# Two expert layers: three instruction blocks merged into one, and a bias added to x earlier

## What was changed

Routing, block phase and combining of a layer become functions that are called one after the other by each engine inside one instruction block. Their buffers are cut out of one arena in shared memory, and the waits that the block ends stood for are semaphores: SyncE waits for the scatters and pads before it loads rows, and for the last stores into z before it loads z. The pad tile shrinks from 15 to 4 blocks, is stored in rounds, and VectorE moves its row numbers on between rounds; layer 0 stores 8 + 8 pad blocks in place of 15 + 8. The biases are stored once, apart from the packed weights. In combining GpSimd multiplies by ln_g alone; VectorE adds ln_b to x, chunk by chunk, in blocks 4 to 11 of the block phase.

```diff
+PADS = 4
+EXTRA = 2 * PADS
+PAD_ROUNDS = ((EXTRA + E) // PADS - 1, E // PADS - 1)
...
-            moe_route(nc, k, layer, t)
-        moe_blocks(nc, k, layer, t)
-        moe_combine(nc, k, layer, t)
+        t.arena, t.rounded = sb("arena", [P, ARENA]), sb("rounded", [P, ARENA_R], FP32R)
...
+        route, ffn, join = moe_route(nc, k, layer, t, ctx), moe_blocks(nc, k, layer, t), moe_combine(nc, k, layer, t, ctx)
+        with nc.Block() as block:
+            @block.sync
+            def _(sp):
+                route.sync(sp)
+                ffn.sync(sp)
+                join.sync(sp)
...
+            @block.gpsimd
+            def _(pool):
+                route.gpsimd(pool)
+                ffn.gpsimd(pool)
+                join.gpsimd(pool)
...
# routing, SyncE
+        def fill(i, block):
+            if i >= PADS:
+                sp.wait_ge(m.pad_moved, PAD_ROUNDS[0] * layer + i // PADS)
+            sp.dma_start(block.rearrange("(p t) d -> p t d", p=P), pad[:, i % PADS, :, :]).then_inc(m.padded[i % PADS], 16)
...
+                if e in (1, E - 1):
+                    first = 0 if e == 1 else PADS
+                    for i in range(first, first + PADS):
...
+                        fill(i, m.xg[at:at + CW, :])
...
+        sp.wait_ge(m.tab_ready, 2 * (layer + 1))
+        for e in range(PADS):
+            fill_after(extra + e, e)
...
+        for b in range(WBUFS):
+            load_block_weights(m, t, sp, b)
+        for e in range(PADS, E):
+            fill_after(extra + e, e)
+        for j in range(PADS):
+            sp.wait_ge(m.padded[j], 16 * (PAD_ROUNDS[0] + 1 if layer == 0 else sum(PAD_ROUNDS) + 2))
+        sp.wait_ge(m.scattered, 16 * TOP * TILES * (layer + 1))
# routing, VectorE
+        def next_pads(r):
+
+            done = r + (PAD_ROUNDS[0] + 1) * layer
+            for j in range(PADS):
+                dve.wait_ge(m.padded[j], 16 * done)
+            ids = pad[:, :, :, D].bitcast(INT32)
+            nc.vector.tensor_scalar(ids, ids, PADS * CW, None, ALU.add).then_inc(m.pad_moved, 1)
...
+            if layer == 0:
+                weight_lo(c)
+                if c in (4, CHUNKS - 1):
+                    next_pads(1 if c == 4 else 2)
+        tables()
+        gates()
+        next_pads(PAD_ROUNDS[layer])
...
# block phase, PE and VectorE
+        pe.wait_ge(m.gates_ready, layer + 1)
+        if layer == 0:
+            pe.wait_ge(k.ssm.dve_set, SETUP_STEPS)
+        turn_in(0)
...
+        def shifted(c):
+
+            tiles = k.x[:, CT * c:CT * c + CT, :]
+            nc.vector.tensor_tensor(tiles, tiles, m.ln_b[:, :].unsqueeze(1).broadcast_to([P, CT, D]), ALU.add).then_inc(m.shift_done, 1)
...
+                if f == AT_OUT and AT_SHIFT <= b < AT_SHIFT + CHUNKS:
+                    shifted(b - AT_SHIFT)
...
# block phase, GpSimd
-                for b in range(NB - OBUFS, NB):
-                    pool.wait_ge(m.returned[b % OBUFS], CT * loaded(b, OBUFS))
# combining, SyncE
+        for b in range(NB - OBUFS, NB):
+            sp.wait_ge(m.returned[b % OBUFS], 16 * CT * (layer * len(range(b % OBUFS, NB, OBUFS)) + b // OBUFS + 1))
# combining, GpSimd
-                    ch.link(nc.gpsimd.tensor_tensor(yb[:, c % 2, :, :], y[:, c % 2, :, :],
-                                                    m.ln_g[:, :].unsqueeze(1).broadcast_to(over), ALU.mult))
-                    nc.gpsimd.tensor_tensor(yb[:, c % 2, :, :], yb[:, c % 2, :, :],
-                                            m.ln_b[:, :].unsqueeze(1).broadcast_to(over), ALU.add).then_inc(m.yb_ready, 1)
+            nc.gpsimd.tensor_tensor(yb[:, c % 2, :, :], y[:, c % 2, :, :],
+                                    m.ln_g[:, :].unsqueeze(1).broadcast_to(over), ALU.mult).then_inc(m.yb_ready, 1)
```

More of the change, by code:

```diff
@@ L105, with __init__, take @@
 AT_EVICT, AT_IN, AT_OUT, AT_ROW = 0, 1, 2, 3
+AT_SHIFT = 4
+ARENA, ARENA_R = 19200, (2 * HBUFS + 4) * CW
+PADS = 4
+EXTRA = 2 * PADS
+PAD_ROUNDS = ((EXTRA + E) // PADS - 1, E // PADS - 1)
+class Carver:
+    def __init__(self, arena, size):
+        self.arena, self.size, self.at = arena, size, 0
+    def take(self, *shape):
+        count = math.prod(shape)
+        flat = self.arena[:, self.at:self.at + count]
+        self.at += count
+        assert self.at <= self.size
+        names = "abcd"[:len(shape)]
+        return flat.rearrange(f"p ({' '.join(names)}) -> p {' '.join(names)}", **dict(zip(names, shape)))
 def moe_place(nc, k):
@@ L234, in moe_layer, with _ @@
         t.w = sb("w", [P, WBUFS, WROW], FP32R)
[L235 to L239, removed]
-            moe_route(nc, k, layer, t)
-        moe_blocks(nc, k, layer, t)
-        moe_combine(nc, k, layer, t)
+        t.arena, t.rounded = sb("arena", [P, ARENA]), sb("rounded", [P, ARENA_R], FP32R)
+        routing = Carver(t.arena, ARENA)
+        t.rows, t.pad, t.xt = routing.take(TOP, TILES, XROW), routing.take(PADS, CT, XROW), routing.take(2, CW)
+        if layer == 0:
+            moe_place_raw(k, routing, Carver(t.rounded, ARENA_R))
+            ssm_place_setup(nc, k, routing)
+            moe_consts(nc, k, t, loads)
+        t.banks = ps("banks", [P, 8, CW])
+        route, ffn, join = moe_route(nc, k, layer, t, ctx), moe_blocks(nc, k, layer, t), moe_combine(nc, k, layer, t, ctx)
[5 more added lines that the diff above has]
+                join.sync(sp)
+            @block.tensor
+            def _(pe):
+                route.tensor(pe)
+                ffn.tensor(pe)
+            @block.scalar
+            def _(act):
+                route.scalar(act)
+                ffn.scalar(act)
+                join.scalar(act)
+            @block.vector
+            def _(dve):
+                route.vector(dve)
+                ffn.vector(dve)
+                join.vector(dve)
+            @block.gpsimd
[3 more added lines that the diff above has]
+                join.gpsimd(pool)
 def load_block_weights(m, t, engine, b):
@@ new lines, in moe_route @@
+    sb, ps = stage_tools(nc, ctx, f"route{layer}")
+    stat, mv = sb("stat", [P, TILES, 6]), sb("mv", [P, TILES, 2])
+    sd, rstd, shift = (sb(n, [P, TILES]) for n in ("sd", "rstd", "shift"))
+    rows, pad = t.rows, t.pad
+    xt = t.xt
+    lg, lg2, tie, pick = (sb(n, [P, 2, CT, E]) for n in ("lg", "lg2", "tie", "pick"))
+    best = sb("best", [P, 2, CT])
+    tops = sb("tops", [P, TOP, TILES])
+    one = sb("one", [P, 2, TOP, CT, E])
+    kept, place = sb("kept", [P, 2, CT, E]), sb("place", [P, 2, CT, E])
@@ new lines, in moe_route @@
+    part = sb("part", [P, 2, TOP, CT, E])
+    step, cum = sb("step", [P, E]), sb("cum", [P, CHUNKS + 1, E])
+    where, idx = sb("where", [P, TOP, TILES]), sb("idx", [P, TOP, TILES], INT32)
+    count, over, blocks, last, gap = (sb(n, [P, w]) for n, w in
+                                      (("count", E), ("over", E * E), ("blocks", E), ("last", E), ("gap", E)))
+    beyond, jump, ahead = sb("beyond", [P, NB, E]), sb("jump", [P, NB, E]), sb("ahead", [P, 2, NB])
+    dd, ex, den = (sb(n, [P, TILES]) for n in ("dd", "ex", "den"))
@@ new lines, in tensor, with transposes, logits, before_me @@
+    def tensor(pe):
+        def transposes(c):
+            pe.wait_ge(m.xn_ready, base + c + 1)
+            if c >= 2:
+                pe.wait_ge(m.xt_ready, base + c - 1)
+            for i in range(CT):
+                done = nc.tensor.transpose(tp[:, c % 2, i * P:(i + 1) * P], rows[:, 0, CT * c + i, 0:D], k.ident[:, :])
+            done.then_inc(m.xt_done, 1)
+        def logits(c):
+            pe.wait_ge(m.xt_ready, base + c + 1)
+            if c:
+                pe.wait_ge(m.dve_sel, 13 * (base + c - 1) + 1)
+            for i in range(CT):
+                done = nc.tensor.matmul(lgp[:, i * E:(i + 1) * E], xt[:, c % 2, i * P:(i + 1) * P], m.gw[:, :],
+                                        start=True, stop=True)
+            done.then_inc(m.logit_done, 1)
+        def before_me(c):
+            pe.wait_ge(m.kp_ready, base + c + 1)
+            pe.wait_ge(m.cum_ready, layer * (CHUNKS + 1) + c + 1)
+            if c:
+                pe.wait_ge(m.dve_pos, 4 * (base + c - 1) + 2)
+            out = pre[:, 0:CT * E].rearrange("p (t e) -> p t e", e=E)
+            nc.tensor.matmul(out, m.before[:, :], kept[:, c % 2, :, :], start=True, stop=False)
+            for i in range(CT - 1):
+                rest = CT - 1 - i
+                nc.tensor.matmul(out[:, i + 1:, :], m.ones[:, :],
+                                 kept[:, c % 2, i, :].unsqueeze(1).broadcast_to([P, rest, E]), start=False, stop=False)
+            nc.tensor.matmul(out, m.ones[:, :], cum[:, c, :].unsqueeze(1).broadcast_to([P, CT, E]),
+                             start=False, stop=True).then_inc(m.pre_done, 1)
+        if layer == 0:
+            pe.wait_ge(k.ident_ready, 2)
+        transposes(0)
+        for c in range(CHUNKS):
+            logits(c)
+            if c + 1 < CHUNKS:
+                transposes(c + 1)
+            before_me(c)
+        pe.wait_ge(m.cum_ready, (layer + 1) * (CHUNKS + 1))
```

(288 more changed lines are left out.)

767 lines of the change are left out of this document (204 added, 563 removed).

## The program it belongs to

```python
x = L0_attn_hidden                                   # 16 x 256 tokens of 128
x = x + 0.5 * _L0_ffn_ref(_layernorm(x), ...)        # expert layer 0
x = x + _L0_attn_ref(_layernorm(x), ...)             # state-space layer
x = x + 0.5 * _L0_ffn_ref(_layernorm(x), ...)        # expert layer 1, same weights
x = x + 0.5 * _L1_ffn_ref(...); x = x + _L1_attn_ref(...); x = x + 0.5 * _L1_ffn_ref(...)

def _moe_forward(x, gate_w, gate_b, w1, b1, w2, b2, ln_g, ln_b):    # E = 8 experts, 2 of them per token
    logits = (x @ gate_w + gate_b) / TEMP
    topk_vals, topk_idx = jax.lax.top_k(logits, TOP_K)
    gate_probs = jax.nn.softmax(masked, axis=-1)     # masked: logits of the two chosen experts
    h = jax.nn.gelu(jnp.einsum('bsd,edf->bsef', x, w1) + b1, approximate=False)
    expert_out = jnp.einsum('bsef,efd->bsed', h, w2) + b2
    out = jnp.einsum('bse,bsed->bsd', gate_probs, expert_out)
    return (out - mu) / jnp.sqrt(var + EPS) * ln_g + ln_b
```

## Where the time went without the edit

| | |
|---|---|
| median of three runs | 1846.75 us (1841.59 to 1848.34) |
| profiled execution: its time, its span | 1846.75 us, 1845.0 us |
| busy share PE, VectorE, ScalarE, Pool | 65%, 69%, 43%, 51% |
| scatter of routing (L554) | 128 issues, mean 983 ns |
| scatter of the block phase (L736) | 184 issues, mean 1122 ns |
| Pool, ln_g (L854) and ln_b (L856) in combining | 16 each, mean 1284 and 1262 ns |
| x plus yb on VectorE (L831) | 16, mean 666 ns |
| stores of pad rows | 23 of 264 KB, 9.9 us to landing (median) |
| indirect store into z, load of z | 3.4 us, 4.0 us to landing (median) |

### One profiled run, no edit

One profiled execution on the slowest core, in us unless ns is written; L12 is line 12 of the kernel. 1 busy time (PEld: TensorE's weight loads), 2 busy tenths in 40 slices (PEclk: granted clock), 3 DMA queues, 4 the chain that ended last, 5 costly groups with the idle time before them and its releaser, 6 DMA issues. The chain is left out here.

```text
span 1845.0 us, 22776 instructions
## 1 busy us (share of the span) xinstructions
PE 1207.7 (65%) x7110; PEld 983.0 (53%) x7110; DVE 1273.7 (69%) x2463; ACT 789.9 (43%) x1572; POOL 941.3 (51%) x740
## 2 busy tenths in 40 slices
PE   3619992077887888867179950266646888874665
PEld 2517881066666666656168830144433888872444
DVE  4726772667777778646257636499847999957994
ACT  3408883445545545533068835133344111113331
POOL 4744674443334333226727754156533988944563
PEclk9999996568878877865589975588858999986887
DMA  5674762100000000001547722000000001110001
GB/s 154 232 261 167 243 236 84 35 1 1 0 0 0 0 0 0 1 1 43 190 132 248 250 73 91 12 0 1 0 7 1 12 12 22 23 23 0 0 1 46
DMA packets 74125, 120.10 MB, mean 65 GB/s; under 512 B 27728, under 2 KB 51136, under 8 KB 67136
## 3 DMA queue, kind: packets, MB, share of 16 engines
q1 hardware_dynamic: 61984, 98.43, 16.5%
q0 software_dynamic: 9984, 20.73, 3.2%
q10 hardware_dynamic: 2080, 0.02, 0.1%
HBM read 79.61 MB, written 39.54 MB: 65 GB/s over the span
## 5 line engine op out<-in xcount | busy, mean ns | idle before, releaser
L736 POOL DMA_INDIRECT moe_z<-ffn_orow,ffn_xb x184 | 206.5, 1122 | 154.3 <-DVE ffn_orow L717 111.0
L710 DVE TENSOR_TENSOR ffn_hl<-ffn_h,ffn_hh 128x512 fp32r<-128x512 f32 x184 | 129.3, 703 | 72.8 <-ACT ffn_h L677 68.1
L554 POOL DMA_INDIRECT moe_xg<-route_rows,route_idx x128 | 125.8, 983 | 53.6 <-issue 36.6
L2057 POOL TENSOR_TENSOR attn_v<-attn_e,attn_qkvw 128x1536 f32<-128x1536 f32 (+1 forms) x32 | 138.1, 4335 | 29.3 <-PE attn_sum L2080 16.0
L1508 POOL TENSOR_TENSOR ssm_l_aul<-ssm_upto,ssm_l_al 128x1024 fp32r<-128x1024 f32 x32 | 89.3, 2809 | 93.7 <-DVE ssm_l_al L1386 93.7
L2080 PE MATMUL attn_sum<-attn_v,const_ident 128*128 128x128 f32 x1024 | 125.4, 285 | 16.7 <-DVE attn_v L2057 13.9
L2080 PEld LDWEIGHTS attn_sum<-attn_v,const_ident 128*128 128x128 f32 x1024 | 122.4, 200 | 19.1 <-DVE attn_v L2057 15.6
L677 ACT ACTIVATE ffn_h<-ffn_up,moe_w 128x512 f32<-128x512 f32 x184 | 125.5, 685 | 0.0
L1669 PE MATMUL fp_g_ps<-fp_wg,fp_xqt 128*128 128x352 f32 x128 | 71.5, 651 | 68.7 <-DVE fp_h L1794 57.1
L676 ACT ACTIVATE ffn_hh<-ffn_up,moe_w 128x512 fp32r<-128x512 f32 x138 | 95.2, 690 | 41.4 <-PE ffn_up L631 27.9
L2114 ACT ACTIVATE attn_e<-attn_score 128x2048 f32<-128x2048 f32 x16 | 30.0, 1878 | 181.6 <-DVE attn_score L2154 181.6
(11 more groups left out here) (335 smaller groups left out, 4134.6 us busy)
## 6 DMA issues: line engine op xcount, KB each, us to landing
moe_w<-moe_wpack SPq DMA_DIRECT2D x46, 1028.0 KB, 5.2
ffn_xb<-moe_xg SPq DMA_DIRECT2D x46, 264.0 KB, 4.7
moe_wpack<-moe_raw_pack SPq DMA_DIRECT2D x8, 1028.0 KB, 4.7
join_z<-moe_z SPq DMA_DIRECT2D x16, 512.0 KB, 4.0
moe_xg<-route_pad SPq DMA_DIRECT2D x23, 264.0 KB, 9.9
moe_raw_w<-in_L_ffn_w_dram SPq DMA_DIRECT2D x16, 256.0 KB, 5.6
moe_z<-ffn_orow,ffn_xb POOLq DMA_INDIRECT x184, 3.4
moe_xg<-route_rows,route_idx POOLq DMA_INDIRECT x128
```

The costliest lines, as they stand in the source:

```text
L554: nc.gpsimd.indirect_dma_start(m.xg[:, :], bass.IndirectOffsetOnAxis(ap=idx[:, j, i:i + 1], axis=0), rows[:, j, i, :], None).then_inc(m.sc ...
L710: nc.vector.tensor_tensor(hl[:, i, :], h[:, i, :], hh[:, i, :].bitcast(FP32), ALU.subtract).then_inc(m.hl_ready, 1)
L736: nc.gpsimd.indirect_dma_start(m.z[:, :], bass.IndirectOffsetOnAxis(ap=xb[:, b % XBUFS, i, D:D + 1].bitcast(INT32), axis=0), orow[:, b % O ...
L2057: return ops.tensor_tensor(cube(out[:, :])[:, keys], cube(e[:, part, :])[:, keys], value, ALU.mult)
```

## Expected

A chain of hand-overs was taken to bound the expert layers, each stopping every engine. 11 + 5 + 12 + 2.6 - 1, about 30 us off 1846.75, gave 1817 us, between 1804 and 1831.

## On the chip

Faster: a run takes 1.7% less time than it did.

The changed kernel takes 1813.76 us (median; 1811.14 to 1820.12) against 1846.24 us before: a ratio of 0.9833, with an interval of 0.9801 to 0.9864. Its profiled execution took 1811.14 us. Timed once more beside further runs of the kernel before, it took 1818.71 us (1818.23 to 1821.45) against 1845.6 us, a ratio of 0.9852 (0.9835 to 0.9868), 26.9 us less.

A forecast was written before the change was run, and what follows sets the result against it.

The forecast's parts named there:

- Pool's addition of the bias: Combining: while Pool runs, four VectorE sums take 2.16 us, against 1.14 us with Pool idle; removing it speeds the loop.
- Six chunks a layer at 1.0 us and 1.3 us at the end: Combining without Pool's bias addition: six chunks of each layer give back 12 us, the addition after the last chunk 2.6 us.
- the hand-over from blocks to combining: Between Pool's last scatter and the first load of z: about 5.5 us of block end and start removed, twice, 11 us.
- The hand-over from routing to blocks: Pool idle 39.29 us in layer 0, 33.98 in layer 1; 2 us and 3 us of it taken back, 5 us.
- 22 us for loading and filling the pipeline: Part of Pool's idle time between routing and blocks, some 22 us in each layer, spent loading and filling the pipeline.
- The VectorE additions in the block phase: 16 added VectorE additions of about 0.67 us each in the block phase, counted as 1 us of cost.
- The slack of VectorE: Block phase: VectorE has slack for the added additions, which are counted as only 1 us.
- the pace: Block phase: ScalarE was said to pace the blocks.

## Looking back

### Why the forecast was right, and which of its terms were not

- The forecast was 1817 us, from a sum of about 30 us. A first timing (1813.76 against 1846.24 us) gave 32.5 us, a second (1818.71 against 1845.6) 26.9, and the stages of the two expert layers, read from the traces, add up to 26.8. The main cause of the gain is the combining: from Pool's first work to the last addition to x, a layer took 38.45 us before and 30.85 after, 15.2 us over both layers. With the bias put back on Pool and the merged block kept, the stage was back at 38.4 us and the kernel took 1832.14 us; the merged block alone gave 11.1 us in the two layers.
- The forecast said that Pool's addition of the bias slows the VectorE sums beside it (2.16 against 1.14 us for four). That was read from one pair of rows, and it holds. An addition on Pool of the same size that nobody waits for brought 2.15 us for the four sums and 1833.78 us, against 1818.71 us of the changed kernel in its second timing. Six chunks a layer at 1.0 us and 1.3 us at the end were forecast as 14.6 us; 15.2 were measured. The Trainium skill says in "SBUF — State Buffer", section "SBUF: two separate sides", that VectorE with two inputs from SBUF and a GpSimd operation that reads SBUF take one pair of ports by an exclusive lock for a whole instruction. The trace agrees: the longest sum took 1381 ns, the median 346, and Pool's additions 1261 to 1403 (median 1372). No run here tells the ports from another thing that the two engines might share.
- The step that failed was the hand-over from blocks to combining. Of the 9.37 us between the last store into z and the first load of z, the forecast put about 5.5 down to the block's end and start and counted them as gone for good, 11 us over both layers. The load did come 8.0 us sooner in each layer (the forecast allowed 3.4 us for the last store to land; 1.38 us are left in all), but the next layer's first instruction came 6.9 us later after the last addition to x: 16.0 us gained and 13.7 given back, 2.3 net. Most of the time was not the block's end and start as such; it was Pool's drain behind its indirect stores (7.56 us at that place before), and it went along to the end that was left (8.90 us, of which 1.3 are the wait for Pool's last instruction). With a drain put between the blocks and the combining, where Pool waits for 12.3 us anyway, the drain at the end fell to 1.37 us and the kernel to 1807.51 us.
- The hand-over from routing to blocks was forecast at 3 us in layer 1 and 2 us in layer 0; it gave 5.6 in layer 1 and 1.05 in layer 0, and the scatters of layer 0 took 1.7 us less, which no run followed up. In layer 1 the drain of 5.29 us that stood between the scatters and the load of rows is gone. In layer 0 its place is taken by a wait: 4 MB of weights and the last four pads are issued from 109.65 us on, and SyncE waited 9.5 us for the pads, until about 128, the last thing before the load of rows. With the pads ahead of the weights the rows were asked for at 120.83 instead of 128.13 and reached TensorE at 131.37 instead of 130.91. The forecast's 22 us for loading and filling the pipeline were 26.3, before and after.
- The VectorE additions in the block phase were counted as 1 us and cost nothing: 143.63 us of that stage before, 143.48 after, 143.46 without them. The slack of VectorE that the term rests on was there, but the pace was not ScalarE's, as the forecast had it: between 170 and 268 us of the trace before, TensorE was busy all 98.0 us and waited for nothing, ScalarE was busy for 83.7 (it waited 9.8 us for TensorE) and VectorE for 69.4; after the change VectorE for 73.6.
- So the figure was right partly by luck, because errors offset: 8.7 us too much on the hand-over to combining, about 6 us too little on the rest (the hand-over and the scatters of routing, the block phase, the combining). The first profiled execution was also helped by the clock: in it the unchanged stretch of the state-space layer took 471.5 us, in the second 480.9. They were the fastest and the slowest of their timings; how much of the 5 us between the two medians is the clock's, two traces don't show.

### What to carry to other kernels

Merging instruction blocks need not remove a drain that is owed to indirect stores on Pool. Here the one between routing and blocks went, and the one between blocks and combining moved to the end that was left. Look up the drain's own duration at each block's end, and place it where Pool is idle. Before an elementwise operation is left on Pool because it is not waited for, look at what VectorE does at that time: two-input sums next to it may pay for it on the path. Compare stage by stage between two traces: an unchanged stage took 9.4 us more in a second trace of the same kernel here.

### What the runs showed of the hardware

- Pool's drain behind 64 indirect stores took 5.29 us and behind 92 stores 7.56 us, 82 to 83 ns a store by division, though all had landed. In the merged block it took 7.6 us with 156 stores since the last drain, so it doesn't simply grow with their number; whether the earlier 64 were cleared meanwhile or there is a ceiling was not tried.
- The stretch of the state-space layer (up to the first scatter of layer 1) took 471.5 to 480.9 us in the seven profiled executions, at mean granted clocks of 0.80 to 0.77 (1 being 2.4 GHz, 0.5 being 1.2 GHz). In the combining before it TensorE had been idle and the granted clock was 0.50, and it was still 0.50 in the first 10 us of the stretch, in all seven; what decides when the clock rises within it stays open.
- One of VectorE's sums of two inputs took 1381 ns beside an addition on Pool that nobody waited for, against a median of 346 ns, and VectorE's last two additions to x in a layer 1.73 to 1.77 us against 0.69.
